# Two node stages regrouped: 160 consecutive nodes per partition, X added by TensorE, normalised rows not stored

## The chip, the cores and the metric

One NeuronCore of a Trainium2 chip runs the whole program as one launch. The metric is the device time of one execution in microseconds (us); lower is better. The engines are TensorE (PE, and PEld for its weight loads), VectorE (DVE), ScalarE (ACT), GpSimd (POOL) and SyncE (SP). SP issues most of the plain DMAs, POOL the indirect ones and a few plain ones.

## The reference, cut to what matters

A graph network of two layers on 20,000 nodes of 256 channels and 10,000 edges. Every block has the form x + block(layernorm(x)). The change touches the end of layer 1: the node part of its graph block, and the choice of the nodes that its feed-forward block works on.

```python
x = x + gat(_layernorm(x), src, dst)            # L0_gnn
x = x + mixture_of_experts(_layernorm(x))       # L0_ffn
# L1_gnn, on h = layernorm(x); h0 = h[:, :64], h1 = h[:, 64:].reshape(n, 64, 3)
sc0, sc1 = h0 @ Wsc0, einsum('ncx,cd->ndx', h1, Wsc1)
o0, o1 = B0 @ WB0 + sc0, einsum('ncx,cd->ndx', B1, WB1) + sc1   # B0, B1: from the edges' messages
n0 = (o0 - mean(o0, 0)) * rsqrt(var(o0, 0) + eps) * gamma0 + beta0
n1 = o1 * (rsqrt(mean(sum(o1 * o1, -1) / 3, 0) + eps) * gamma1)
x = x + concat([n0, n1.reshape(n, 192)], -1)
# L1_ffn, on h = layernorm(x)
weights = h @ wr + br
kept = the 9999 nodes with the largest weights
y[kept] = (gelu(h[kept] @ w1 + b1) @ w2 + b2) * weights[kept]
x = x + h + y                                   # y is zero for the others
```

## The kernel before

All sums of messages lie in a DRAM array D, the node rows in a DRAM array X (20,480 rows of 1 KB, 480 of them padding), and the result is built in `out`. The program runs stage after stage with a barrier between them. A stage is one block of five instruction streams that wait for each other on semaphores. The edge, routing, expert (`moe`) and message stages come first and are not touched. Then come:

- **stage_node_sums** (`ns`), 40 tiles of 512 nodes, written as a hardware loop over pairs of tiles. SP loads a tile of X (`rows_of`: node j*128+p goes to partition p, so a tile is 512 pieces of 1 KB). DVE takes mean and variance (L180, L185), ACT the root (L192), DVE subtracts and scales into `xn`, the 64 scalar channels (L1352) and the 192 vector channels regrouped by component (L1353). PE transposes `xn` (L1856), ACT copies it to `xt` (L1835), PE multiplies by `w_sc` (L1864) and adds D by a product with the identity (L1866; D is loaded by POOL, L1780), ACT copies the sum to `o`, which stays in SBUF for all nodes (L1840), and DVE takes statistics over the nodes (L1812).
- **stage_norm_factors** (`nf`): a factor and a shift for each channel.
- **stage_node_update** (`nu`), again 40 tiles in pairs: ACT scales `o` into `nt` (L1990), PE transposes it back (L2010), DVE adds it to the loaded rows of X (L2031, L2032), takes statistics (L180, L185), normalises into `xn` (L201), takes the product with `wr` (L2044) and adds rows and `xn` into `base` (L2050). SP stores `xn` to XN (L1962), then `base` to `out` (L1964), then issues the load of X for two tiles on (L1954); it does these in this order and waits before each store.
- **stage_select** (`se`): a search by bits for the threshold, and a slot for each kept node, from its rank in node order (`order`, L2161 to L2167).
- **stage_ffn** without experts (`mod`): 16 blocks of 640 kept nodes. POOL gathers their rows of `out` and of XN (L1071) three blocks ahead, PE transposes the XN rows (L1290) and multiplies (L1281 to L1283), DVE splits values in two (L1242, L1253, L1254) and adds (L1194, L1217), POOL scatters into `out` (L1081).

Of the kernel before, what the change touches and what calls it, by code (L numbers as in the profile page):

```python
# [47 lines left out]
FAR = 3.0e38  # L48
GAT_IN = HEADS + C
# [894 lines left out]
def stage_ffn(nc, d, s, psum, moe):  # L944
# [20 lines left out]
    with Stage(nc, tag) as m:  # L965
        tab = [m.sb(f"tab{r}", [P, FT, 2], I32) for r in range(R)] if moe else []
        rows = [m.sb(f"rows{r}", [P, FT, C]) for r in range(R)]
        xn = [m.sb(f"xn{r}", [P, FT, C]) for r in range(2 if moe else R)]
        NX = len(xn)
# [43 lines left out]
        with nc.Block() as block:  # L1013
# [37 lines left out]
            def _(pool):  # L1051
                if moe:
                    pool.memset(zeros[:, :, :], 0.0).then_inc(zeros_made, 1)
                for t in rows + ([] if moe else xn):
                    pool.memset(t[:, :, :], 0.0).then_inc(zeroed, 1)  # L1055
# [4 lines left out]
                def gather(i, k):  # L1060
# [8 lines left out]
                    for j in range(FT):  # L1069
                        for t, src in ((rows[r], d["X"] if moe else d["base"]),) + (() if moe else ((xn[r], d["XN"]),)):  # L1070
                            pool.indirect_dma_start(  # L1071
                                out=t[:, j, :], out_offset=None, in_=src,
                                in_offset=bass.IndirectOffsetOnAxis(ap=entry(i, k, j, 0), axis=0),
                                bounds_check=NP - 1, oob_is_err=False).then_inc(rows_in[r], 16)
# [90 lines left out]
            def _(dve):  # L1165
# [19 lines left out]
                def normalise(k):  # L1185
                    ln_apply(dve, chain, deviation, rows[k % R], mv[:, k % 2], sd[:, k % 2], xn[k % 2], FT, xn_ready)
# [11 lines left out]
                def finish(k):  # L1198
# [15 lines left out]
                    else:  # L1214
                        wait(dve, loaded[r].add())
# [5 lines left out]
                def body(i):  # L1221
                    for k in range(M):
# [4 lines left out]
                        if at_start(i, k) or at_start(i, k - 1):  # L1227
                            chain.skip(FINISH)
                            if not moe:
                                loaded[(k - 2) % R].skip()  # L1230
                        else:
                            steps = finish(k - 2)
                        if moe and not last_block:
                            statistics(k + 1)
                        for j in range(FT):
# [9 lines left out]
                            if j == 2 and moe and not last_block:  # L1245
# [16 lines left out]
                if moe:  # L1262
                    statistics(0)
                    normalise(0)
# [9 lines left out]
            def _(pe):  # L1274
                tt, th, tr = turned.writer(), hidden.writer(), result.writer()
                xn_in, w1_in, w2_in, x_in, h_in = Tally(xn_ready), Tally(w1_split), Tally(w2_split), Tally(x_split), Tally(h_split)
                loaded = [Tally(rows_in[r], 16 * FT * 2) for r in range(R)]
# [9 lines left out]
                def turn(k, j):  # L1287
                    bank = turned.take(pe, tt)
                    for c in range(2):
                        last = pe.transpose(bank[:, c * P:(c + 1) * P], xn[k % NX][:, j, c * P:(c + 1) * P], s.ident[:, :])  # L1290
# [24 lines left out]
                def body(i):  # L1315
                    for k in range(M):

                        wait(pe, xn_in.add() if moe else loaded[k % R].add())
# [14 lines left out]
                all_rounds(pe, body, tt, th, tr, x_in, h_in, *((xn_in, w1_in, w2_in) if moe else loaded))  # L1333
# [407 lines left out]
def stage_node_sums(nc, d, s, psum):  # L1741


    with Stage(nc, "ns") as m:
        rows, dd, xn = ([m.sb(f"{n}{b}", [P, G, C]) for b in range(2)] for n in ("rows", "dd", "xn"))
        xt = [m.sb(f"xt{b}", [P, 2, GR]) for b in range(2)]
        w_sc = m.sb("w_sc", [P, 2, P])
        st, mv, sd = m.sb("st", [P, 2, G, 6]), m.sb("mv", [P, 2, G, 2]), m.sb("sd", [P, 2, G])
        w_in, rows_in, dd_in = m.sem("w_in"), m.sems("rows_in"), m.sems("dd_in")
        own, stats_ready, sd_ready, xn_ready = (m.sem(n) for n in ("own", "stats_ready", "sd_ready", "xn_ready"))  # L1750
        passed = m.sems("passed", 3)
        on_act = m.banks("on_act", 0, 8, psum)
        with nc.Block() as block:
            @block.sync
            def _(sp):
                sp.dma_start(w_sc[:, :, :], d["w_sc"]).then_inc(w_in, 16)
                used = Tally(xn_ready)

                def body(i):
                    for b in range(2):  # L1760
                        g = i * 2 + b

                        wait(sp, used, 1)
                        used.add()
                        sp.dma_start(rows[b][:, :, :], rows_of(d["X"], g * GR, G)).then_inc(rows_in[b], 16)

                rounds(sp, NG // 2, body, used)

            @block.gpsimd
            def _(pool):  # L1770
                summed = Tally(on_act.full, 2)

                def body(i):
                    for b in range(2):
                        g = i * 2 + b


                        wait(pool, summed, 1 - b)
                        hold(pool, passed[2])
                        pool.dma_start(dd[b][:, :, :], rows_of(d["D"], g * GR, G)).then_inc(dd_in[b], 16)  # L1780
                    summed.add(4)

                rounds(pool, NG // 2, body, summed)

            @block.vector
            def _(dve):
                chain, deviation, loaded = Tally(own), Tally(sd_ready), [Tally(rows_in[b], 16) for b in range(2)]
                kept, turned = Tally(on_act.empty), Tally(on_act.full)

                def body(i):  # L1790
                    for b in range(2):
                        wait(dve, loaded[b].add())
                        ln_stats(dve, chain, passed[0], rows[b], st[:, b], mv[:, b], G, stats_ready)
                    for b in range(2):

                        wait(dve, turned, 6 - 2 * b)
                        hold(dve, passed[0])
                        ln_apply_planar(dve, chain, deviation, rows[b], mv[:, b], sd[:, b], xn[b], G, xn_ready)
                    turned.add(8)
                    if isinstance(i, int):  # L1800
                        kept.skip(8)
                    else:
                        o_stats(i - 2)

                def o_stats(i):
                    for b in range(2):
                        g = i * 2 + b

                        wait(dve, kept.add(6 if b == 0 else 2))
                        hold(dve, passed[0])  # L1810
                        for k in range(2):
                            dve.bn_stats(s.ost[:, k, bass.ds(g, 1), :].rearrange("p a n -> p (a n)"), s.o[:, k, bass.ds(g * GR, GR)])  # L1812

                rounds(dve, NG // 2, body, chain, deviation, kept, turned, *loaded, lead=2)
                for k in (2, 1):
                    o_stats(NG // 2 - k)

            @block.scalar
            def _(act):
                stats, read = Tally(stats_ready), on_act.reader()  # L1820

                def body(i):
                    for b in range(2):
                        ln_deviation(act, stats, mv[:, b], sd[:, b], s.eps, sd_ready)
                    if isinstance(i, int):
                        read.skip(8)
                    else:
                        empty(i - 1)

                def empty(i):  # L1830

                    for b in range(2):
                        for k in range(2):
                            bank = on_act.get(act, read)
                            act.activation(xt[b][:, k, :], bank[:, :], ACT.Copy).then_inc(on_act.empty, 1)  # L1835
                    for b in range(2):
                        for k in range(2):
                            bank = on_act.get(act, read)
                            hold(act, passed[1])
# [550 lines left out]
```

## Time and profile before

| | us |
|---|---|
| median of 3 runs | 3662.81 |
| lowest and highest | 3651.82, 3663.49 |
| the profiled execution | 3651.06 |
| its span, first to last instruction | 3649.4 |
| ns stage, first DMA issue to that of nf | 2344.7 to 2605.9 |
| nu stage, first DMA issue to that of se | 2615.7 to 2996.0 |
| se stage | 2996.0 to 3127.5 |
| mod stage | 3127.5 to the end |

Over the whole span PE is busy for 76%, DVE for 70%, ACT for 42% and POOL for 38%. Starts in the rows are us from the start of the span.

### The profile page before, as it was taken

Reading aid. Unit: us, or ns where it says so; the run is one execution under the profiler, and the core shown is the slowest. Engines: PE = TensorE matmul, PEld = TensorE weight load, DVE = VectorE, ACT = ScalarE, POOL = GpSimd, SP = SyncE. Lnnn points to the kernel's source line nnn. Section 1 sums busy time; section 2 is a strip of 40 time slices with the busy share of each in tenths; the row PEclk is TensorE's granted clock in tenths of the full one; section 3 lists DMA queues with packets and bytes.
Section 4 is the critical chain, followed back from the end, with each engine's and each line's share of the span. In section 5 each row is a group of like instructions: output and inputs, shape, how many; then the busy total and the mean of one; then the engine's idle time right before and its main releaser. Section 6 shows DMA issues by size and latency. Waiting matters only on the chain. (4 is left out here: it accounts for less than half of the span.)

```text
span 3649.4 us, 55260 instructions
## 1 busy us (share of the span) xinstructions
PE 2763.0 (76%) x18076; PEld 2444.0 (67%) x18076; DVE 2564.7 (70%) x6251; ACT 1539.5 (42%) x3190; POOL 1381.6 (38%) x1263
## 2 busy tenths in 40 slices
PE   6773887199999999999994898488511114699998
PEld 5652332099999999999994666366411114699998
DVE  6763455178888888888884777499788878455554
ACT  4652554144445444454443777244211110244443
POOL 7676255623433434334324453111000000545552
PEclk9886888599999999999997999699755556799999
DMA  8642687212121221212102232155355550112220
GB/s 249 190 106 82 165 164 137 71 53 69 50 67 59 74 75 54 84 58 73 33 19 86 93 100 84 59 179 169 121 172 168 166 164 1 57 54 69 68 68 29
DMA packets 230724, 350.08 MB, mean 96 GB/s; under 512 B 66456, under 2 KB 173450, under 8 KB 227840
## 3 DMA queue, kind: packets, MB, share of 16 engines
q1 hardware_dynamic: 168912, 192.22, 18.4%
q0 software_dynamic: 60944, 133.56, 12.2%
q10 hardware_dynamic: 624, 21.18, 1.7%
q8 instruction: 137, 2.24, 0.3%
q14 instruction: 107, 0.88, 0.1%
HBM read 239.28 MB, written 152.74 MB: 107 GB/s over the span
## 5 line engine op out<-in xcount | busy, mean ns | idle before, releaser
L1281 PE MATMUL bank<-moe_w_high,moe_h_high 128*128 128x256 f32 x1600 | 467.3, 292 | 14.2 <-DVE moe_h_low L1254 12.1
L1282 PE MATMUL bank<-moe_w_low,moe_h_high 128*128 128x256 f32 x1600 | 454.8, 284 | 0.0
L1283 PE MATMUL bank<-moe_w_high,moe_h_low 128*128 128x256 f32 x1600 | 454.7, 284 | 0.0
L1148 ACT ACTIVATE moe_h_raw<-bank,moe_b 128x320 f32<-128x320 f32 x640 | 335.4, 528 | 221.7 <-PE bank L1283 216.2
L1081 POOL DMA_INDIRECT scratch_X<-moe_rows,moe_tab x200 | 220.0, 1100 | 538.9 <-DVE moe_rows L1217 490.2
L1281 PE MATMUL bank<-moe_x_high,moe_w_high 128*128 128x320 f32 x1280 | 396.6, 310 | 6.0 <-DVE moe_w_low L1178 6.0
L1282 PE MATMUL bank<-moe_x_low,moe_w_high 128*128 128x320 f32 x1280 | 396.2, 310 | 0.0
L1283 PE MATMUL bank<-moe_x_high,moe_w_low 128*128 128x320 f32 x1280 | 396.2, 309 | 0.0
L1071 POOL DMA_INDIRECT moe_rows<-scratch_X,moe_tab x200 | 259.9, 1299 | 237.3 <-DMA moe_tab<-scratch_moe_table 182.2
L1281 PEld LDWEIGHTS bank<-moe_w_high,moe_h_high 128*128 128x128 f32 x1600 | 309.1, 193 | 20.2 <-DVE moe_h_low L1254 16.4
L1282 PEld LDWEIGHTS bank<-moe_w_low,moe_h_high 128*128 128x128 f32 x1600 | 309.4, 193 | 0.0
L1283 PEld LDWEIGHTS bank<-moe_w_high,moe_h_low 128*128 128x128 f32 x1600 | 308.8, 193 | 0.0
L2010 PE MATMUL bank<-ident,nu_nt 128*128 128x128 f32 x320 | 72.0, 418 | 285.0 <-ACT nu_nt L1990 285.0
L1254 DVE TENSOR_TENSOR moe_h_low<-moe_h_raw,moe_h_high 128x640 fp32r<-128x640 f32 x320 | 264.1, 825 | 11.0
L1152 ACT ACTIVATE moe_y<-bank,moe_tab 128x256 f32<-128x256 f32 x200 | 95.0, 475 | 396.9 <-PE bank L1283 396.9
L2010 PEld LDWEIGHTS bank<-ident,nu_nt 128*128 128x128 f32 x320 | 64.9, 225 | 291.8 <-issue 287.3
L1281 PEld LDWEIGHTS bank<-moe_x_high,moe_w_high 128*128 128x128 f32 x1280 | 241.1, 188 | 6.4 <-DVE moe_w_low L1178 6.4
L1282 PEld LDWEIGHTS bank<-moe_x_low,moe_w_high 128*128 128x128 f32 x1280 | 241.2, 188 | 0.0
L1283 PEld LDWEIGHTS bank<-moe_x_high,moe_w_low 128*128 128x128 f32 x1280 | 240.9, 188 | 0.0
L723 POOL DMA_INDIRECT scratch_moe_table<-rt_entry,rt_slot x160 | 160.7, 1004 | 174.7 <-PE bank L894 75.2
L1253 DVE CAST moe_h_high<-moe_h_raw 128x640 fp32r<-128x640 f32 x320 | 166.5, 520 | 71.9 <-ACT moe_h_raw L1148 67.1
L1055 POOL MEMSET mod_rows<- 128x1280 f32 x4 | 4.5, 1167 | 532.1 <-POOLq L155 532.1
(380 smaller groups left out, 7931.6 us busy)
## 6 DMA issues: line engine op xcount, KB each, us to landing
rt_rows<-scratch_X SPq DMA_DIRECT2D x40, 512.0 KB, 12.3
scratch_D<-moe_zeros SPq DMA_DIRECT2D x40, 512.0 KB
ns_rows<-scratch_X SPq DMA_DIRECT2D x40, 512.0 KB, 4.0
ns_dd<-scratch_D POOLq DMA_DIRECT2D x40, 512.0 KB
nu_rows<-scratch_X SPq DMA_DIRECT2D x40, 512.0 KB, 4.7
scratch_XN<-nu_xn SPq DMA_DIRECT2D x40, 512.0 KB
out<-nu_base SPq DMA_DIRECT2D x40, 512.0 KB
moe_w_raw<-in_moe_w SPq DMA_DIRECT2D x16, 1024.0 KB
```

The source lines that it names most:

```text
L723: pool.indirect_dma_start(out=d["moe_table"], out_offset=bass.IndirectOffsetOnAxis(ap=slot[:, t:t + 1], axis=0), in_=entry[:, t, :], in_of ...
L1055: pool.memset(t[:, :, :], 0.0).then_inc(zeroed, 1)
L1071: pool.indirect_dma_start(out=t[:, j, :], out_offset=None, in_=src, in_offset=bass.IndirectOffsetOnAxis(ap=entry(i, k, j, 0), axis=0), bou ...
L1081: pool.indirect_dma_start(out=DST, out_offset=bass.IndirectOffsetOnAxis(ap=entry(i, k, j, 0), axis=0), in_=rows[r][:, j, :], in_offset=Non ...
L1148: act.activation(h_raw[:, f % RING, half * HF:(half + 1) * HF], bank[:, 0:HF], fn, bias=b1[q][:, f:f + 1]).then_inc(hidden.empty, 1)
L1152: act.activation(y[k % 2][:, j, :], bank[:, 0:C], ACT.Copy, scale=entry(i, k, j, 1).bitcast(F32)).then_inc(result.empty, 1)
L1253: then(dve.tensor_copy(h[0][:, f, :], h_raw[:, f % RING, :]))
L1254: dve.tensor_tensor(h[1][:, f, :], h_raw[:, f % RING, :], h[0][:, f, :].bitcast(F32), ALU.subtract).then_inc(h_split, 1)
L1281: pe.matmul(out, a[0][sa], b[0][sb], start=start, stop=False)
L1282: pe.matmul(out, a[0][sa], b[1][sb], start=False, stop=False)
L1283: return pe.matmul(out, a[1][sa], b[0][sb], start=False, stop=stop)
L2010: last = pe.transpose(bank[:, o:o + P], nt[b][:, k, j * P:(j + 1) * P], s.ident[:, :])
```

## The change

Both node stages work on 125 partitions instead of 128, and partition p holds the 160 consecutive nodes from 160p on. A tile is four of them in each partition (500 nodes, a piece of 4 KB per partition), 40 tiles in all, with the loops written out and three buffers for the loads. In `ns` ACT makes the 192 vector channels of `xn` by a scale and a bias, DVE still the 64 scalar ones. In `nu` PE adds X in PSUM (a product of the identity with the rows, then the transposes of `nt` as products with the identity, into the same place); DVE takes statistics and the product with `wr` from PSUM, the latter before normalising (with `wr` less its mean, scaled by 1/deviation at the end); ACT makes `base` from PSUM with one scale and one bias per row. Nothing is stored to XN. `se` writes for each node a mean and a factor, and `mod` gathers those 8 bytes beside the row of `out` and restores the normalised row on DVE. `order` becomes a scan along a partition and a one-column product. `nf` loses two small statistics.

```diff
+def spans(dram, n):
+    return dram[0:N, :].rearrange("(p t) c -> p t c", p=ROWS)[:, n * GN:(n + 1) * GN, :]
 # stage_node_sums
+                for n in range(NG):
+                    if n >= NR:
+                        sp.wait_ge(scalars_ready, n - NR + 1)
+                        sp.wait_ge(vectors_ready, n - NR + 1)
+                    sp.dma_start(rows[n % NR][0:ROWS, :, :], spans(d["X"], n)).then_inc(rows_in[n % NR], 16)
...
+                for n in range(NG + 4):        # DVE
+                    if n < NG:
+                        statistics(n)
+                    if 0 <= n - 1 < NG:
+                        scalars(n - 1)         # reciprocal, off, 4 x 64 channels of xn
+                    if 0 <= n - 4:
+                        batch_statistics(n - 4)
...
+                    for j in range(GN):        # ACT, vectors(n)
+                        last = act.activation(xn[n % NX][0:ROWS, j, H1:C].rearrange("p (x c) -> p x c", x=3), planar(rows[n % NR][0:ROWS, j, :]), ACT.Identity,
+                                              bias=off[b][0:ROWS, j:j + 1], scale=sd[b][0:ROWS, j:j + 1])
 # stage_node_update
+                for n in range(NG + 2):        # SP
+                    if n < NG:
+                        if n >= NR:
+                            sp.wait_ge(added, n - NR + 1)
+                        sp.dma_start(rows[n % NR][0:ROWS, :, :], spans(d["X"], n)).then_inc(rows_in[n % NR], 16)
+                    if n == 0:
+                        sp.dma_start(wr[:, :], d["wr"]).then_inc(w_in, 16)
+                        sp.dma_start(d["out"][N:NP, :], d["X"][N:NP, :]).then_inc(pad_out, 16)
+                    if n >= 2:
+                        q = n - 2
+                        sp.wait_ge(base_ready, q + 1)
+                        sp.dma_start(spans(d["out"], q), base[q % NB][0:ROWS, :, :]).then_inc(base_out[q % NB], 16)
...
+                        act.wait_ge(factors_ready, q + 1)     # ACT, q = n - 2, after nt(n) and the root of n - 1
+                        for j in range(GN):
+                            last = act.activation(base[q % NB][0:ROWS, j, :], sum_at(q, j), ACT.Identity,
+                                                  bias=off[q % 2][0:ROWS, j:j + 1], scale=grow[q % 2][0:ROWS, j:j + 1])
+                        last.then_inc(base_ready, 1)
...
+                    for j in range(GN):        # PE, after rows_in and nt_ready
+                        pe.matmul(out, s.ident[0:ROWS, 0:ROWS], rows[n % NR][0:ROWS, j, :], start=True, stop=False)
+                        pe.matmul(out[:, 0:H1], nt[n % 2][:, 0, js], s.ident[:, 0:H1], start=False, stop=False)
+                        pe.matmul(vec[:, 0, :], nt[n % 2][:, 0, js], s.ident[:, H1:P], start=False, stop=False)
+                        last = pe.matmul(vec[:, 1:3, :], nt[n % 2][:, 1, js], s.ident[:, :].rearrange("p (x c) -> p x c", x=2), start=False, stop=True)
+                    last.then_inc(added, 1)
...
+                for n in range(NG + 1):        # DVE
+                    if n < NG:
+                        statistics(n)          # waits for added, n
+                    if n >= 1:
+                        factors(n - 1)
+                    if n < NG:
+                        dots(n)
 # stage_ffn, mod
-                for t in rows + ([] if moe else xn):
+                for t in rows + mk:
                     pool.memset(t[:, :, :], 0.0).then_inc(zeroed, 1)
...
+                    for j in range(FT):        # DVE, normalise(k + 1) in block k, and once ahead of block 0
+                        ins = dve.tensor_scalar(xn[k % 2][:, j, :], rows[r][:, j, :], mk[r][:, j, 0:1], mk[r][:, j, 1:2], ALU.subtract, ALU.mult)
```

## Rows read from the trace of the kernel before

**Rows 1.** Busy time by stage: stretch, length, busy us (instructions), clock, DMA share, GB/s.

```profile
core 0: us, PE busy (x) PEld busy (x) DVE busy (x) ACT busy (x) POOL busy (x), PEclk, DMA share, GB/s
2344.00:2606.00 262.00, 199.98 (x1120) 150.16 (x1120) 231.77 (x760) 97.60 (x200) 30.12 (x40) 0.88 0.52 161
...
2616.00:2998.00 382.00, 72.04 (x320) 64.94 (x320) 320.37 (x1244) 70.29 (x120) 0.00 (x0) 0.55 0.51 166
...
3110.00:3649.00 539.00, 491.41 (x3704) 488.92 (x3702) 269.78 (x380) 218.78 (x497) 279.43 (x248) 0.95 0.19 58
```

**Rows 2.** DVE groups of the ns stage, 2380 to 2580 us.

```profile
L1353 DVE TENSOR_SCALAR ns_xn<-ns_rows,ns_mv,ns_sd 128x192 f32<-128x192 f32 x134 | 70.8, 528 | 0.0
...
L1812 DVE BATCH_NORM_STATS2 ost<-o x68 | 42.0, 686 | 0.0
```

**Rows 3.** Waits of the nu stage: who waited for whom, us, times, longest.

```profile
PE bank L2010 <- ACT nu_nt L1990: 285.0, 20, 15.7
DVE nu_rows L2031 <- DMA nu_rows<-scratch_X: 36.4, 39, 5.3
```

**Rows 4.** Timeline of nu: start, us, engine, what; idle before it and releaser.

```profile
2962.29 1.41 DVE L180 BATCH_NORM_STATS2 nu_st<-nu_rows 128x6 f32<-128x256 f32 x4
...
2964.15 0.18 DVE L198 RECIPROCAL nu_sd<-nu_sd 128x4 f32<-128x4 f32 x1
...
2964.36 1.38 DVE L201 TENSOR_SCALAR nu_xn<-nu_rows,nu_mv,nu_sd 128x256 f32<-128x256 f32 x4
2964.74 2.93 ACT L1990 ACTIVATE nu_nt<-o,shift,factor 128x512 f32 x4 [0.19 <-issue]
...
2973.62 0.37 SPq L1964 DMA_DIRECT2D out<-nu_base  x1
2974.20 0.39 SPq L1954 DMA_DIRECT2D nu_rows<-scratch_X  x1
...
2978.78 0.22 DVE L2031 TENSOR_TENSOR nu_rows<-nu_rows,bank 128x64 f32<-128x64 f32 x1 [0.26 <-DMA nu_rows<-scratch_X]
```

**Rows 5.** One stretch of the se stage: two weight loads of 1 MB alone.

```profile
3003.00:3004.00 1.00, 0.23 (x2) 0.15 (x1) 0.62 (x4) 0.00 (x0) 0.00 (x0) 0.50 1.02 418
```

**Rows 6.** ACT groups of the message stage, by form.

```profile
L1493 ACT ACTIVATE ms_xn<-ms_rows,ms_off,ms_sd 128x192 f32<-128x192 f32 x80 | 51.2, 640 | 0.0
...
L1513 ACT ACTIVATE ms_u<-bank,ms_kc 128x512 f32<-128x512 f32 x20 | 15.6, 778 | 5.0 <-PE bank L1696 5.0
...
L1513 ACT ACTIVATE ms_u<-bank,ms_kc 128x80 f32<-128x80 f32 x1 | 0.4, 418 | 0.2 <-PE bank L1696 0.2
```

**Rows 7.** PE timeline at the start of ns.

```profile
2367.70 2.05 PE L1864 MATMUL bank<-ns_xt,ns_w_sc 128*128 128x512 f32 x2 [5.45 <-ACT ns_xt L1835]
2369.54 1.91 PE L1866 MATMUL bank<-ident,ns_dd 128*128 128x128 f32 x8
2371.25 1.06 PE L1864 MATMUL bank<-ns_xt,ns_w_sc 128*128 128x512 f32 x2
2372.14 1.05 PE L1866 MATMUL bank<-ident,ns_dd 128*128 128x128 f32 x8
2373.03 1.02 PE L1864 MATMUL bank<-ns_xt,ns_w_sc 128*128 128x512 f32 x2
```

**Rows 8.** Timeline of se, the first call of order.

```profile
3046.91 0.24 DVE L2161 CAST se_h<-se_eq 128x160 bf16<-128x160 f32 x1
...
3049.53 0.30 DVE L2170 TENSOR_SCALAR se_pos<-se_pos,se_room 128x160 f32<-128x160 f32 x1
```

**Rows 9.** Timeline of mod: its start, and DVE and POOL in one block.

```profile
3131.88 4.49 POOL L1055 MEMSET mod_xn<- 128x1280 f32 x4
...
3445.02 1.00 POOL L1071 DMA_INDIRECT mod_xn<-scratch_XN,table  x1 [0.30 <-issue]
...
3451.11 0.48 DVE L1194 SCALAR_TENSOR_TENSOR mod_y<-mod_b,table,mod_y 128x256 f32<-128x256 f32 x1
...
3453.72 0.49 DVE L1194 SCALAR_TENSOR_TENSOR mod_y<-mod_b,table,mod_y 128x256 f32<-128x256 f32 x1 [2.13 <-ACT mod_y L1152]
```

More of the change, by code:

```diff
@@ L1069, in gather @@
                     for j in range(FT):
-                        for t, src in ((rows[r], d["X"] if moe else d["base"]),) + (() if moe else ((xn[r], d["XN"]),)):
+                        for t, src in ((rows[r], d["X"] if moe else d["base"]),) + (() if moe else ((mk[r], d["factors"]),)):
                             pool.indirect_dma_start(
@@ L1755, in _ @@
             def _(sp):
[L1756 to L1767, printed above, removed]
+                for n in range(NG):
[4 more added lines that the diff above has]
+                    if n == 0:
+                        sp.dma_start(w_sc[:, :, :], d["w_sc"]).then_inc(w_in, 16)
@@ L1769, in _ @@
             @block.gpsimd
             def _(pool):
[L1771 to L1783, printed above, removed]
+                for n in range(NG):
+                    if n >= ND:
+                        pool.wait_ge(summed, n - ND + 1)
+                    pool.dma_start(dd[n % ND][0:ROWS, :, :], spans(d["D"], n)).then_inc(dd_in[n % ND], 16)
@@ L1785, in _ @@
             @block.vector
             def _(dve):
[L1787 to L1816, printed above, removed]
+                chain = Tally(own)
@@ new lines, in then, with statistics @@
+                def then(ins):
+                    ins.then_inc(own, 1)
+                    wait(dve, chain.add())
+                def statistics(n):
+                    b = n % 2
+                    dve.wait_ge(rows_in[n % NR], 16 * (n // NR + 1))
+                    for j in range(GN):
+                        last = dve.bn_stats(st[b][0:ROWS, j, :], rows[n % NR][0:ROWS, j, :])
+                    then(last)
+                    if n >= 2:
+                        dve.wait_ge(vectors_ready, n - 1)
+                    for j in range(GN):
+                        last = dve.bn_aggr(mv[b][0:ROWS, j, :], st[b][0:ROWS, j, :])
+                    last.then_inc(stats_ready, 1)
@@ L1893, in _ @@
                 dve.wait_ge(c_in, 48)
-                g, n = N // GR, N % GR
-                for k in range(2):
-                    last = dve.bn_stats(s.ost[:, k, g, :], s.o[:, k, g * GR:g * GR + n])
-                then(last)
                 for k in range(2):
@@ L2054, in then, with statistics @@
                     wait(dve, chain.add())
-                xr = Tally(xn_ready)
-                rounds(dve, NG // 2, body, chain, deviation, read, xr, base_gone, *loaded, *old)
+                def statistics(n):
+                    dve.wait_ge(added, n + 1)
+                    for j in range(GN):
+                        last = dve.bn_stats(st[n % 2][0:ROWS, j, :], sum_at(n, j))
+                    then(last)
+                    for j in range(GN):
+                        last = dve.bn_aggr(s.mv[0:ROWS, n * GN + j, :], st[n % 2][0:ROWS, j, :])
+                    last.then_inc(stats_ready, 1)
```

347 lines of the change are left out of this document (181 added, 166 removed).

## The prediction

> **What bounds the kernel now.** I read the busy times by stage first [rows 1]. In the two stages that the change rewrites, PE is not the limit: in ns DVE is busy for 231.77 of 262 us, in nu for 320.37 of 382, while PE works 72.04 us in nu at a mean granted clock of 0.55, that is mostly at the lower of its two levels, 1.2 GHz. In ns the largest DVE group is the regrouping of 192 channels at 528 ns, followed by the statistics over nodes at 686 ns [rows 2]. The waits of nu say the same from the other side: PE waits 285.0 us for nt, which ACT holds back until DVE has emptied the banks, and DVE waits only 36.4 us for the loads of X, 0.9 us a time [rows 3]. So today both stages run at DVE's pace, 261.2 us for ns (6.5 per tile) and 380.3 us for nu (9.5 per tile), first issue to the next stage's first issue. In mod PE is busy for 491.41 of 539 us and DVE for half; what hangs on the path there is the start.
>
> DMA is not the limit now: the engines are half busy in both stages (0.52 and 0.51). That is the number to watch, since the change alters how each transfer is cut.
>
> **The new cycle in nu, step by step.** SP issues, in this order, the load of tile n, the store of base n-2, the load of n+1. The store waits for base n-2, so the load of n+1 stands behind that wait, although its buffer has long been free. Base n-2 needs the factors of n-2, which DVE makes after the statistics of n-1, and those need PE's sum of n-1. PE then needs the load for sum n+1. So a ring runs over two tiles: sum n-1, statistics, factors, base n-2, store and load, sum n+1. The other tile in between runs a ring of its own. The prices of the ring:
>
> - Statistics from start to the reciprocal: 2964.15 - 2962.29 = 1.86 us. The reciprocal to the next instruction 0.21, and two more operations of that size 0.4. That is 2.5 [rows 4]. The statistics now read PSUM. No row here shows that, and DVE's work per tile would be under 320.37 / 40 = 8.0 us even if nothing were taken from it.
> - Base: four ACT operations of 256 elements from PSUM with scale and bias. Between 418 ns at 80 elements and 778 at 512 [rows 6], 256 lie at 565 ns; four without overlap are 2.26 us.
> - Store and load: before, the store was issued at 2973.62, the load behind it at 2974.20, and its data let DVE go at 2978.78: 5.16 us [rows 4]. Two transfers of 524,288 B at 166 GB/s / 0.51 = 325 GB/s [rows 1] are 3.23 us of that; 1.9 stay as a fixed part.
> - The new transfers are 125 pieces of 4 KB, 512,000 B. Every transfer that the DMA rows here price has 128 partitions, which sixteen engines share equally. 125 pieces can't be shared equally by sixteen; the most engines that can share them equally are five. The ends are sixteen engines with at most 8 pieces each (nothing lost) and five. One engine moves 418 / 16 = 26.1 GB/s when all are busy [rows 5]. Over five, a transfer takes 512,000 / 130.6 GB/s = 3.9 us; over sixteen, 1.2. I take five, because equal shares are all that these transfers have shown. Store and load then take 7.8 us of data and 1.9 fixed.
> - PE's sum per node column: one product of 256 columns and three of 128 or 64, the latter priced like 128. At the higher level 512 columns take 0.89 us and 128 columns 0.89 / 4 = 0.22; at the lower 1.84 and 0.43 [rows 7]. That gives 4 x (0.44 + 0.66) = 4.4 us or 4 x (0.92 + 1.29) = 8.8 us a tile. After an idle time of 5.45 us, PE worked for 3.55 us at the lower level before the higher came [rows 7]. A ring of 10 us per tile leaves PE idle for a similar time, so I take 3.55 us slow (1.8 us worth of the 4.4) and 2.6 fast: 6.2.
> - Two handovers between engines at 0.1.
>
> Sum: 2.5 + 2.26 + 9.7 + 6.2 + 0.2 = 20.9 us for two tiles, 10.4 a tile. Store and load alone fill five engines for 7.8 of these, so they fit. The stage: the first two sums are done about 20 us after the first issue (two loads 1.9 + 7.8 queue up, a slow sum of 8.8), then 19 rings, 397, then base, its store and the barrier, 11. That is 428 against 380.3: **+48**. DVE loses most of its work in nu, and the ring gives it back as idle time.
>
> On how a transfer is shared out, the Trainium skill, "DMA: Bandwidth & Descriptors", section "Why a DMA increments its semaphore by 16 and not by 1", speaks against this change: a transfer issued by SP or ACT runs on the largest number of engines, up to sixteen, that divides the slowest dimension on both sides, and 100 partitions get ten. No run so far shows it for 125. By it the sum would be the one above, by an even share the one of the third rival; it also says that some plain copies issued by GpSimd use all sixteen.
>
> **The new cycle in ns.** The load of n+3 waits for both halves of xn n. DVE makes the factors of n+2 only after the statistics of n+3, and ACT needs them for the vector half of n+2. Ring over two tiles: load 1.9 + 3.9, and 1.2 for the share of D's transfer (POOL issues it; spread over sixteen it is 512,000 / 418 GB/s, and 1.2 on average too if it moves from five to five), statistics 1.86, reciprocal and offset 0.4, two handovers 0.2, four ACT operations of 192 regrouped channels at 640 ns [rows 6] 2.56. Sum 12.0, or 6.0 a tile. The engines stay below: ACT 97.60 / 40 + 2.56 = 5.0, PE 199.98 / 40 = 5.0, DVE 231.77 / 40 - 4 x 0.53 = 3.7 [rows 1, 2]. The stage: three loads queue up, 13.6, then 5.0 to the second xn, 19 rings 228, and 7.5 for the last transposes, products, copies and statistics: 254 against 261.2, **-7**. Without the contention it is 10.8 and -30.
>
> **The rest.** Where mod starts, the clearing of xn (4.49 us, ahead of the first gather) goes, clearing mk is priced at 0.1, and a first normalising comes in, five of the subtractions of which four take 1.38 us [rows 4, 9]: 1.8. Net -2.6; ends -4.4 (hidden) and 0. In each of the 16 blocks the same 1.8 us goes into a DVE idle time of 2.13 us; the last gather of that block was issued at 3445.02 and normalising starts after 3451.11 [rows 9], so it waits for nothing. If that cover were gone it would be 16 x 1.8 = 29 us. POOL issues as many gathers as before. In se, `order` took 3049.53 - 3046.91 = 2.62 us, twice [rows 8]; a third goes, -1.8 (ends 0 and -5.2). The new operations at the start of se stand ahead of the wait for constants, and the store of mean and factor is done long before mod. nf loses 0.3. Together **-4.7**. The removed stores of XN cost nothing now, as DMA was half idle.
>
> **Sum.** +48 - 7 - 4.7 = +36 us on the profiled execution's 3651.06 (its span plus 1.7 around it). That execution stands 12 us below the median of the runs, 3662.81, where most runs are; I set the sum on the median: 3699, less 3 for the one run that is as low as the profiled one: 3696. What a measurement here can tell from no change is about 0.3%, 11 us.
>
> **Rivals.**
> 1. PE at the lower level throughout, 8.8 a sum: the ring is 23.5, nu 478, in all +85, 3748. For it: the clock of 0.55 in nu now [rows 1]. Against it: PE would then work 8.8 of 11.8 us, and in ns, with 5.0 of 6.5, the clock was 0.88.
> 2. PE at the higher level throughout, 4.4: ring 19.1, nu 394, in all about +2, no change, 3665. Against it: gaps of 5 us between sums.
> 3. The other side: 125 pieces spread evenly. Store and load are 1.9 + 2.4, gaps stay under 3 us and PE at 4.4; ring 13.7, nu 15 + 260 + 8 = 283 (-97), ns bound by ACT and PE at 5.0, 218 (-43): in all -145, 3518; with slow sums -110. The price decides from seven engines on: with 39.2 / k us of data a ring of 19.0 (no change in all) needs k = 6.6. For it: nothing in these rows forbids an uneven share. Against it: none shows one.
>
> **How the numbers follow.** Five engines and a mixed clock 0.62, their own range 3660 to 3735 (no contention in ns at one end, a sum near 8 at the other); rival 1 0.14; rival 2 0.10; rival 3 0.12; 0.02 for others. The range 3640 to 3745 takes in the first three and leaves out rival 3 and the tails. Slower: 0.60 + 0.14 = 0.74. Same: 0.10. Faster: 0.12 + 0.02 of the first case's tail + 0.02 for others = 0.16.
>
> **What would show it.** In the profile after, the time from issue to landing of the loads of X should rise from 4.6 us [rows 4] to about 7 in ns and 9 in nu; if it stays below 5, the five engines are wrong and rival 3 holds. nu should show sums 10.4 us apart, with PE waiting for the load of X, not for nt, and DVE idle for half the time; ns 6.0 a tile, with DVE's statistics waiting for X. The granted clock in nu should lie between 0.6 and 0.8. The prediction is wrong if nu is below 380 us.

## The result and the profile after

The changed kernel takes 3789.59 us (median of 4 runs, 3785.67 to 3791.19), the kernel before 3657.86 (4 runs, 3651.82 to 3663.49): a ratio of 1.0355, 95% interval 1.034 to 1.0371. It is slower, as forecast, but by 132 us and not by 36; 3789.59 lies above the predicted range. The profiled execution has a span of 3786.1 us against 3649.4.

The span is cut as in the prediction, at SP's first issue of each stage (in ns the first load of X, in mod the first clearing by POOL); all in us:

| part | before | predicted | after |
|---|---|---|---|
| stages ahead of ns (unchanged) | 2344.2 | 2344.2 | 2350.6 |
| ns | 261.6 | 254 | 291.8 |
| nf | 9.8 | 9.5 | 9.8 |
| nu | 380.3 | 428 | 487.6 |
| se | 131.5 | 129.7 | 128.2 |
| mod | 521.9 | 519.3 | 518.1 |

For ns before the prediction had 261.2, which is 0.4 less. The first line is scatter: in the runs below, whose code ahead of ns is that of the kernel before or of the changed one, ns starts between 2340.55 and 2354.06 us. nf, se and mod came out within 1.5 us. So nearly all of the miss is in the two rewritten stages: +59.6 us in nu and +37.8 in ns, against the forecast.

The windows by stage of the kernel after, columns as in [rows 1]:

```profile
core 0: us, PE busy (x) PEld busy (x) DVE busy (x) ACT busy (x) POOL busy (x), PEclk, DMA share, GB/s
2350.60:2642.40 291.80, 196.94 (x1120) 149.32 (x1120) 163.29 (x640) 175.83 (x360) 21.07 (x40) 0.90 0.49 142
2652.20:3139.80 487.60, 244.30 (x1280) 219.80 (x1280) 140.28 (x765) 144.46 (x280) 0.00 (x0) 0.70 0.24 86
3268.00:3786.00 518.00, 476.52 (x3616) 474.76 (x3616) 279.35 (x448) 218.75 (x497) 273.84 (x248) 0.96 0.14 41
```

DVE's work in nu fell from 320.37 to 140.28 us [rows 1], and yet the stage is 107 us longer. PE, the busiest engine, works for half of it. The DMA share fell too, from 0.51 to 0.24: a reader who takes a low mean share for a free resource is misled here, since the mean is over sixteen engines.

The waits of the kernel after, first in ns and then in nu (us in all, times, longest):

```profile
DVE ns_st L1798 <- DMA ns_rows<-scratch_X: 125.0, 39, 22.5
...
DVE nu_st L2045 <- PE bank L2031: 325.9, 40, 17.0
...
PE bank L2028 <- DMA nu_rows<-scratch_X: 229.8, 32, 11.8
```

In nu PE no longer waits for nt, as in [rows 3], but for the load of X; all else waits behind it. In ns it is DVE's statistics that wait for X: 22.5 us ahead of the first tile, 2.7 us for each of the others. Both are the waits that the prediction named.

The timeline of nu after, over one period of two tiles (start, us, engine, what; idle before it and releaser):

```profile
2789.60 1.42 DVE L2045 BATCH_NORM_STATS2 nu_st<-bank 125x6 f32<-125x256 f32 x4 [16.77 <-PE bank L2031]
...
2791.80 1.94 ACT L2012 ACTIVATE nu_base<-bank,nu_off,nu_grow 125x256 f32<-125x256 f32 x4
...
2793.76 0.27 SPq L1985 DMA_DIRECT2D out<-nu_base  x1
...
2794.08 0.34 SPq L1978 DMA_DIRECT2D nu_rows<-scratch_X  x1
2794.40 1.42 DVE L2045 BATCH_NORM_STATS2 nu_st<-bank 125x6 f32<-125x256 f32 x4 [1.25 <-PE bank L2031]
...
2798.55 0.27 SPq L1985 DMA_DIRECT2D out<-nu_base  x1
2798.87 0.72 SPq L1978 DMA_DIRECT2D nu_rows<-scratch_X  x1
2805.81 1.22 PE L2028 MATMUL bank<-nu_rows,ident 125*125 125x256 f32 x2 [11.45 <-DMA nu_rows<-scratch_X]
...
2812.88 1.43 DVE L2045 BATCH_NORM_STATS2 nu_st<-bank 125x6 f32<-125x256 f32 x4 [14.95 <-PE bank L2031]
2813.57 0.70 PE L2028 MATMUL bank<-nu_rows,ident 125*125 125x256 f32 x2 [0.73 <-DMA nu_rows<-scratch_X]
```

The predicted ring can be read off it: statistics at 2789.60, the store of base at 2793.76, the load behind it at 2794.08, its data at PE at 2805.81, statistics again at 2812.88. That is 23.28 us against the 20.9 of the forecast, and over the stage it is 23.9: the statistics of tile 1 start at 2670.41, those of tile 39 at 3123.96, 19 rings later. The ring shown is one of the shortest. From statistics to store each of the nineteen takes 4.16 us, from store to sum 11.8 to 12.8, 12.05 in the mean; the sum, from PE's first product to the statistics, takes 7.0 to 8.9 us, 7.66 in the mean, since it starts cold, that is, at the lower of PE's two clock levels. Three of the nineteen are at that level throughout, as here:

```profile
2995.74 1.22 PE L2028 MATMUL bank<-nu_rows,ident 125*125 125x256 f32 x2 [11.66 <-DMA nu_rows<-scratch_X]
...
3004.62 1.42 DVE L2045 BATCH_NORM_STATS2 nu_st<-bank 125x6 f32<-125x256 f32 x4 [16.96 <-PE bank L2031]
```

One thing was not foreseen: the two rings go in step. The other ring's store and load stand at 2798.55 and 2798.87, its sum follows the first with 0.7 us of idle time, and the long idle time, 11.45 us, stands ahead of every second sum only.

In ns, the timeline shows one load and the statistics that wait for it (three loads are drawn together in the second row):

```profile
2500.74 1.40 DVE L1798 BATCH_NORM_STATS2 ns_st<-ns_rows 125x6 f32<-125x256 f32 x4 [2.51 <-DMA ns_rows<-scratch_X]
...
2505.17 13.00 SPq L1775 DMA_DIRECT2D ns_rows<-scratch_X  x3
...
2513.49 1.41 DVE L1798 BATCH_NORM_STATS2 ns_st<-ns_rows 125x6 f32<-125x256 f32 x4 [2.31 <-DMA ns_rows<-scratch_X]
```

The load issued at 2505.17 lets the statistics go at 2513.49: 8.3 us, where 7.0 were priced with D's share; the mean over the stage is 8.8. From the first statistics at 2361.38 to the last at 2619.73 it is 6.62 us a tile, against 6.0.

In mod the timeline of POOL answers to [rows 9]: clearing mk takes 0.24 us where clearing xn took 4.49.

```profile
3268.00 4.48 POOL L1063 MEMSET mod_rows<- 128x1280 f32 x4 [646.69 <-POOLq L158]
3272.41 0.24 POOL L1063 MEMSET mod_mk<- 128x10 f32 x4
```

### The profile page after: what moved, and what is told of

The parts are those of the page before. It is cut to its first block and busy times, and to the rows that moved or that the text cites. A ratio compares the mean times of both kernels' runs of the same rounds, so it can differ in the third digit from the quotient of the medians.

```text
span 3786.1 us, 54991 instructions
## 1 busy us (share of the span) xinstructions
PE 2939.2 (78%) x19036; PEld 2601.4 (69%) x19036; DVE 2341.3 (62%) x5730; ACT 1691.8 (45%) x3510; POOL 1367.5 (36%) x1263
## 5 line engine op out<-in xcount | busy, mean ns | idle before, releaser
L1291 PEld LDWEIGHTS bank<-moe_w_high,moe_h_high 128*128 128x128 f32 x1600 | 308.1, 193 | 20.2 <-DVE moe_h_low L1265 16.4
L2028 PE MATMUL bank<-nu_rows,ident 125*125 125x256 f32 x320 | 129.5, 494 | 230.1 <-DMA nu_rows<-scratch_X 229.8
L2045 DVE BATCH_NORM_STATS2 nu_st<-bank 125x6 f32<-125x256 f32 x160 | 56.9, 418 | 325.9 <-PE bank L2031 325.9
L2028 PEld LDWEIGHTS bank<-nu_rows,ident 125*125 125x125 f32 x320 | 62.9, 244 | 236.9 <-DMA nu_rows<-scratch_X 236.9
```

The source lines that it names most:

```text
L1291: pe.matmul(out, a[0][sa], b[0][sb], start=start, stop=False)
L2028: pe.matmul(out, s.ident[0:ROWS, 0:ROWS], rows[n % NR][0:ROWS, j, :], start=True, stop=False)
L2045: last = dve.bn_stats(st[n % 2][0:ROWS, j, :], sum_at(n, j))
```

## Experiments

Theory A: a transfer of 125 pieces runs on five DMA engines, and the loads stand behind base in SP's order; both together set the pace. Against it: the order alone (B), or that PE's clock does it (C). Times in the headings are of the whole kernel; where the number of runs is given it is their median, the others were run once. In the traces whose ns is that of the changed kernel, ns takes 286.8 to 299.4 us, and in those whose nu is, nu takes 485.4 to 488.5; differences within these ranges mean nothing.

**1. The transfers cut into 112 and 13 pieces: 3593.52 us** (4 runs, 3588.1 to 3595.89; ratio to the kernel before 0.9823, 0.9806 to 0.9839). 112 can be shared equally by sixteen engines. All three transfers were edited so, and the waits count both parts; ns:

```
-sp.dma_start(rows[n % NR][0:ROWS, :, :], spans(d["X"], n)).then_inc(rows_in[n % NR], 16)
+for a, z in ((0, 112), (112, 125)):
+    sp.dma_start(rows[n % NR][a:z, :, :], spans(d["X"], n)[a:z]).then_inc(rows_in[n % NR], 16)
...
-dve.wait_ge(rows_in[n % NR], 16 * (n // NR + 1))
+dve.wait_ge(rows_in[n % NR], 32 * (n // NR + 1))
```

> The changed kernel, with each 125-piece transfer that SP issues (the loads of X in ns and nu, the stores of base in nu) cut into two, of 112 and of 13 pieces: 112 can be shared equally by sixteen engines, 13 by thirteen, so that the busiest engine has 8 pieces in place of 25. Order of SP, rings and waits stay. Theory (equal shares, so five engines): store and load lose about 7 us per ring in nu, sums stay warmer (4.4 to 7.0 us), the pair of tiles takes 13 to 16 us in place of 23.3 and nu 280 to 330 us in place of 488; ns is then held by PE at about 5 us a tile, 215 to 230 in place of 292. In all 3510 to 3565 us. Rival (the order of SP and the length of the ring set the time, not the transfers): two more DMA issues per load and store, 3780 to 3810.

ns fell from 291.8 to 223.0 us, as expected. nu fell from 487.6 to 356.7, which is 131 us, but not to the 280 to 330 expected, so the whole is 28.5 us above the range. One period of SP and DVE in nu of this kernel:

```profile
2774.18 0.77 SPq L1988 DMA_DIRECT2D out<-nu_base  x2
...
2774.99 1.35 SPq L1980 DMA_DIRECT2D nu_rows<-scratch_X  x2
...
2780.50 1.21 PE L2031 MATMUL bank<-nu_rows,ident 125*125 125x256 f32 x2 [6.16 <-DMA nu_rows<-scratch_X]
```

From the store's issue to the sum it is 6.3 us in place of 12.05; the ring is 17.4 us (sums start cold at 2763.13 and 2780.50). What was expected too low is the rest: the four issues of a ring and a sum that starts cold after 6 us of idle time (6.9 us at 2763.13). So the order alone (B) is not the cause.

**2. The same number of transfers, cut into 96 and 29: 3862.53 us.** The edit is that of experiment 1 with the cut at 96.

> The same number of transfers as with 112 and 13, but cut at 96 and 29. 96 can be shared equally by sixteen engines (6 pieces each), 29 is prime, so by one engine only. Theory: the busiest engine has up to 35 pieces in place of 25, a transfer takes 1.4 times its 4.6 us, and the kernel gets slower than with 125 pieces: nu +60 to +110, ns +25 to +50, in all 3850 to 3960 us. Rival (two smaller transfers in flight are what helps, wherever their pieces go): like the cut at 112, 3510 to 3600.

Slower than uncut: ns 346.4 us, nu 511.8. That two smaller transfers help by themselves is ruled out; what counts is how their pieces divide. nu rose by 24 us, less than the 60 to 110 expected, ns by 55, a little more than its 25 to 50. The trace shows why nu rose so little. A store and a load take some 13.8 us from the store's issue to the sum, 1.7 more than the 12.05 uncut. But here the two rings go half a period apart, and PE waits ahead of every sum:

```profile
PE bank L2031 <- DMA nu_rows<-scratch_X: 224.1, 39, 13.1
```

These 39 idle times are 224.1 / 39 = 5.7 us in the mean and no longer 11.45 ahead of every second sum, and the sums take 6.9 us and not 7.66. The ring is 24.9 us, 1.0 more, which over 19 rings is 19 of the 24.

**3. Only ns cut into 112 and 13: 3720.70 us.**

> Only the loads of X in ns are cut into 112 and 13 pieces; nu keeps 125. Theory: ns falls from 292 to 215 to 230 us (PE's 4.9 us of work a tile is next), nu stays at 480 to 495; in all 3715 to 3735. Rival (ns waits for the load because three loads share the queues with the transfer of D, at whatever cut): ns stays at 280 to 300, in all 3780 to 3800.

ns 227.3, nu 487.0. The two stages don't touch each other, and D's transfer, which POOL issues and which was left at 125, does not hold ns.

**4. Single transfers measured: 3893.34 us.** Ahead of nf, SP issues and waits:

```
+for k in (128, 128, 125, 125, 124, 124, 120, 120, 112, 112, 100, 100, 96, 96, 29, 29, 13, 13):
+    sp.dma_start(probe[0:k, :, :], d["X"][0:k * 160, :].rearrange("(p t) c -> p t c", p=k)[:, 0:GN, :]).then_inc(probe_in, 16)
+    sp.wait_ge(probe_in, ...)
```

> The changed kernel with a measurement put ahead of nf: SP issues single loads of 4 KB pieces from X, each alone and waited for, two each of 128, 125, 124, 120, 112, 100, 96, 29 and 13 pieces, and then stores to out of 128, 125 and 112, which nu overwrites. Read is the time from one issue to the next. Theory (the largest number of engines up to sixteen that divides the pieces): pieces on one engine 8, 25, 31, 8, 7, 10, 6, 29, 1, so about 3.2, 5.8, 6.8, 3.2, 3.0, 3.5, 2.9, 6.4 and 2.1 us: 13 pieces fewer than 125 cost half, and 29 pieces cost more than 125. Rival (uneven shares are made): the time falls evenly with the size from 3.2 to 2.1 us, 125 like 128. The kernel gets 80 to 130 us longer by the measurement itself.

Some of SP's issues in the timeline (128 twice, 125 twice, 29 twice, 13 twice); the next issue starts when the transfer has landed:

```profile
2638.99 0.35 SPq L1910 DMA_DIRECT2D nf_probe<-scratch_X  x1
...
2642.72 0.34 SPq L1910 DMA_DIRECT2D nf_probe<-scratch_X  x1
...
2646.16 0.27 SPq L1910 DMA_DIRECT2D nf_probe<-scratch_X  x1
...
2652.80 0.27 SPq L1910 DMA_DIRECT2D nf_probe<-scratch_X  x1
...
2706.18 0.22 SPq L1910 DMA_DIRECT2D nf_probe<-scratch_X  x1
...
2712.77 0.22 SPq L1910 DMA_DIRECT2D nf_probe<-scratch_X  x1
2719.70 0.30 SPq L1910 DMA_DIRECT2D nf_probe<-scratch_X  x1
...
2721.67 0.30 SPq L1910 DMA_DIRECT2D nf_probe<-scratch_X  x1
```

From all 24 issues, us from one to the next, mean of two:

| pieces of 4 KB | 128 | 125 | 124 | 120 | 112 | 100 | 96 | 29 | 13 |
|---|---|---|---|---|---|---|---|---|---|
| engines that share them equally | 16 | 5 | 4 | 15 | 16 | 10 | 16 | 1 | 13 |
| pieces on one engine | 8 | 25 | 31 | 8 | 7 | 10 | 6 | 29 | 1 |
| load | 3.6 | 6.7 | 7.7 | 4.4 | 3.6 | 4.0 | 3.5 | 6.8 | 2.0 |
| store | 2.7 | 6.1 | | | 3.1 | | | | |

The time goes with the pieces on one engine and not with the size: 29 pieces take as long as 125, and 120 take two thirds of 125. Only equal shares fit this; experiment 5 counts the five engines in another way. All loads but 13 pieces took 0.4 to 1.2 us longer than expected, 125 took 6.7 against 5.8. The DMA share during one load of 125 pieces:

```profile
2652.80:2659.62 6.82, 0.00 (x0) 0.00 (x0) 0.00 (x0) 0.00 (x0) 0.00 (x0) 0.50 0.24 75
```

If five engines carry it, each is busy for 0.24 x 16 / 5 x 6.82 = 5.2 us, where the data at the full rate is 3.9.

**5. The load of n+1 ahead of the store of n-2, transfers uncut: 3626.52 us.**

```
-for n in range(NG + 2):
+for n in range(NG + 3):
...
-    if n >= 2:
-        q = n - 2
+    if n >= 3:
+        q = n - 3
         sp.wait_ge(base_ready, q + 1)
```

> The changed kernel with one thing moved: in nu SP issues the load of tile n+1 ahead of the store of base n-2 (stores lag by three tiles in place of two), all transfers still of 125 pieces. Theory (five engines, and the loads stand behind base in SP's order): the ring through base and store is gone, and nu then goes at the pace of the five engines alone, two transfers of 4.5 to 4.9 us a tile: 9.0 to 9.8 us in place of 11.65, nu 370 to 420 in place of 488, in all 3670 to 3725 us. PE still waits for the load of X, by 2 to 4 us a tile. Rival (SP's order holds nothing): 3780 to 3800. Second rival (the order was all of it, the transfers spread anyway): nu under 300, below 3600.

nu 339.1 us: below the 370 to 420 expected, but far from the 225 that experiment 6 reaches. Its window over 200 us of nu:

```profile
2700.00:2900.00 200.00, 145.95 (x823) 131.56 (x821) 86.89 (x475) 91.20 (x177) 0.00 (x0) 0.84 0.32 131
```

131 GB/s at a DMA share of 0.32, which is 5.1 of sixteen engines, each at 131 / 5 = 26.2 GB/s, the rate of [rows 5]. Two transfers in 1,024,000 / 131 = 7.8 us: kept full, the five engines take the predicted 3.9 us a transfer. My expectation was too high because it took the 4.5 to 4.9 of transfers that are waited for. Both halves of A hold a share: without the ring through base the five engines are the limit.

**6. Both: cut into 112 and 13, and the load ahead: 3457.51 us** (4 runs, 3450.8 to 3461.73; ratio to the kernel before 0.9447, 0.9432 to 0.9463).

> Both: all transfers of 125 pieces cut into 112 and 13, and in nu the load of n+1 issued ahead of the store of n-2. Theory: with neither five engines nor the ring left, nu is held by PE's own work, 4.4 us a tile at the higher level of its clock, 6.8 where it starts cold, or by the transfers, about 3.4: nu 195 to 290 us in place of 356 with the cut alone, ns as with the cut, 222. In all 3430 to 3530 us. Rival (with the cut, PE or the issue of four transfers a tile already holds nu): 3585 to 3600, as with the cut alone.

nu 225.4 us, 5.6 a tile, ns 223.1. PE is busy for 187 of the 225 us of nu at a clock of 0.96. With the transfers spread and out of the ring, the change is worth what its own operations promise.

**7. PE kept busy with eleven idle products after each even sum: 3767.38 us.**

```
-DEPTH = 4
+DEPTH = 3
...
+if n >= 2 and n % 2 == 0:
+    for _ in range(11):
+        pe.matmul(s.banks[:, 6, 0:512], s.ident[:, :], s.o[:, 0, 0:512], start=True, stop=True)
```

> The changed kernel, with PE given idle work: after each even sum of nu eleven products of 512 columns (about 9.8 us at the higher level, into a bank that nobody reads; the ring of banks is three deep in place of four to free it), which fall into the idle time of 11.45 us ahead of each odd sum. Nothing else is changed. Theory (the odd sum takes 7.0 us because PE starts it at the lower level): it falls to 4.4 to 4.8, the pair of tiles takes 20.9 in place of 23.3 us, nu 435 to 450 in place of 488, in all 3735 to 3755. Rival (the odd sum waits for pieces of its load, not for its clock): nu as it was, 3785 to 3800.

**8. The same with eight: 3789.95 us.**

> As the run with eleven idle products, with eight (22 became 9.6 us long there, so these are 7.0 us): there they still ran when the load landed, so part of the gain was hidden. Theory (the odd sum is 7.0 us long for its cold start alone): odd sums 4.4 to 4.8, the pair of tiles 20.7 to 21.5, nu 435 to 450, in all 3735 to 3755. Rival (the clock falls anyway in the 4 us of idle time that are left ahead of the load): nu 475 to 490, 3775 to 3795.

An odd sum in each, from PE's first product to DVE's statistics, eleven products first:

```profile
2824.78 0.60 PE L2028 MATMUL bank<-nu_rows,ident 125*125 125x256 f32 x2
...
2829.35 1.43 DVE L2048 BATCH_NORM_STATS2 nu_st<-bank 125x6 f32<-125x256 f32 x4 [10.26 <-PE bank L2031]
```

```profile
2807.78 1.21 PE L2028 MATMUL bank<-nu_rows,ident 125*125 125x256 f32 x2 [4.54 <-DMA nu_rows<-scratch_X]
...
2814.88 1.42 DVE L2048 BATCH_NORM_STATS2 nu_st<-bank 125x6 f32<-125x256 f32 x4 [14.93 <-PE bank L2031]
```

With eleven, PE works until the load is there and the sum takes 4.6 us; with eight, 4.5 us of idle time are left, and it takes 7.1, as without them. So the cold start costs 2.5 us in this ring, as the theory says, and 3.0 in the mean (7.66 against 4.6), and the rival of the eight products holds: the clock falls in the idle time that is left. nu is 465.9 us with eleven, 488.1 with eight. The expected 435 to 450 was missed, since in the run with eleven the idle products ended only when the sum started, and the even sum ahead of them fell to the lower level after 2.2 us of idle time (6.1 us), as most even sums of this run do. Of nu's miss, C explains what the cold sums take beyond the 6.2 us forecast: 1.5 us a ring, 28 us.

**9. The two rings set apart: 3790.81 us.** The load of tile 2 waits once for the second sum:

```
+if n == 2:
+    sp.wait_ge(added, 2)
```

> The changed kernel with one more wait: SP holds the load of tile 2 in nu until PE's second sum is done, once. In the run of the change the two rings go in step: the store and load of one ring are issued 4.8 us behind those of the other, and the long idle time of PE stands ahead of every second sum only. The wait should set the second ring half a period off. Theory (store and load take 12.05 us in place of 9.7 because the other ring's pair is in the same five engines): apart they take 10.2 to 11, each sum starts after some 4 us of idle time and takes about 6, a ring 20.6 to 21.5 us, nu 435 to 465 in place of 488, in all 3735 to 3770. Rival (a transfer of 125 pieces takes 4.9 us by itself, and the step of the rings plays no part): nu 480 to 495, 3780 to 3800.

nu 484.0 us, as the rival says, but the run can't decide. The rings did start apart (stores at 2680.58, 2693.94, 2700.86, 2717.14), but the next store, at 2722.42, is only 5.3 us behind, and from there on they are in step, so they weren't apart long enough to price it. The next run prices it, and the theory falls there.

**10. Groups of transfers of 125 pieces measured: 3892.97 us.** As experiment 4, each group waited for as a whole:

```
+for what in ("L", "SL", "SL", "SLSL", "SLSL", "LLL", "LLL"):
...
+for k in (128, 128, 125, 125, 29, 29, 13, 13):
+    pool.dma_start(probe[1][0:k, :, :], ...).then_inc(pool_in, 16)
+    pool.wait_ge(pool_in, ...)
```

> A second measurement ahead of nf in the changed kernel, all with 125 pieces of 4 KB and each group waited for: SP issues one load; a store and a load, twice; store, load, store, load, twice; three loads, twice; then POOL issues single loads of 128, 125, 29 and 13 pieces, two each. Theory of the prediction (1.9 fixed and 3.9 us of data each): 5.8, 9.7, 17.5 and 13.6 us. By what single transfers took in the first measurement (2.0 fixed, 4.8 each): 6.7, 11.5, 21.1 and 16.4 us. The store and load of the run of the change, 12.05 us, and its four transfers, 19.8, lie between or above. POOL's loads: with all sixteen engines 125 pieces take as long as 128 and 29 less; with the rule for SP 125 take about 3.2 us longer than 128, and 29 as long as 125. The measurement itself adds 110 to 150 us.

The issues of SP: one load, then a store and a load twice, then the first store of each group of four transfers:

```profile
2629.09 0.25 SPq L1911 DMA_DIRECT2D nf_probe<-scratch_X  x1
2635.89 0.27 SPq L1914 DMA_DIRECT2D out<-nf_probe  x1
2636.21 0.34 SPq L1911 DMA_DIRECT2D nf_probe<-scratch_X  x1
2647.53 0.27 SPq L1914 DMA_DIRECT2D out<-nf_probe  x1
...
2659.19 0.27 SPq L1914 DMA_DIRECT2D out<-nf_probe  x1
...
2678.78 0.27 SPq L1914 DMA_DIRECT2D out<-nf_probe  x1
```

One load 6.80 us, a store and a load 11.64 and 11.66, two of each 19.59 (2659.19 to 2678.78). A store and load all alone take nearly the 12.05 of the ring in nu, so the other ring adds 0.4 us at most. Each further pair costs 19.59 - 11.65 = 7.9 us, 3.97 a transfer. What is left of the first pair is 11.65 - 7.94 = 3.7 us, not 1.9. Three loads take 14.8 us (2713.33 to 2728.11), between the 13.6 and 16.4 of the two theories: without a store 2.8 to 2.9 us are left over the data, for one load as for three.

POOL's issues, 128, 125 and 29 pieces, two each:

```profile
2728.39 0.56 POOL L1932 DMA_DIRECT2D nf_probe<-scratch_X  x1 [116.12 <-DMA nf_probe<-scratch_X]
2733.11 0.55 POOL L1932 DMA_DIRECT2D nf_probe<-scratch_X  x1 [4.17 <-DMA nf_probe<-scratch_X]
2737.18 0.54 POOL L1932 DMA_DIRECT2D nf_probe<-scratch_X  x1 [3.52 <-DMA nf_probe<-scratch_X]
2742.12 0.53 POOL L1932 DMA_DIRECT2D nf_probe<-scratch_X  x1 [4.40 <-DMA nf_probe<-scratch_X]
2746.94 0.51 POOL L1932 DMA_DIRECT2D nf_probe<-scratch_X  x1 [4.29 <-DMA nf_probe<-scratch_X]
2749.59 0.50 POOL L1932 DMA_DIRECT2D nf_probe<-scratch_X  x1 [2.14 <-DMA nf_probe<-scratch_X]
```

128 pieces take 4.7 and 4.1 us, 125 take 4.9 and 4.8, 29 take 2.65. POOL's transfers are not bound to five engines or one.

**11. The kernel before, with its loads of X in nu cut into 125 and 3: 3780.01 us.**

```
-sp.dma_start(rows[b][:, :, :], rows_of(d["X"], g * GR, G)).then_inc(rows_in[b], 16)
+for a, z in ((0, 125), (125, 128)):
+    sp.dma_start(rows[b][a:z, :, :], rows_of(d["X"], g * GR, G)[a:z]).then_inc(rows_in[b], 16)
```

> The kernel before, with one edit: its loads of X in nu are cut into 125 and 3 partitions. Nothing else of the change is in it. Theory: each load then takes some 3 to 5 us longer (25 of its pieces, in four parts of 1 KB, fall on each of five engines), of which DVE has little slack for the first of a pair and none for the second: nu 440 to 510 us in place of 380, in all 3715 to 3790 us. Rival (the shape of a transfer costs nothing, the new ring in nu does all): 3655 to 3670.

nu 496.5 us, 116 more, in a kernel that has nothing else of the change. DVE's wait for X answers to [rows 3]:

```profile
DVE nu_rows L2032 <- DMA nu_rows<-scratch_X: 147.2, 40, 8.9
```

It rose from 36.4 us to 147.2, by 111 of the 116.

**12. The loads of nu issued by POOL, uncut; ns cut as in 3: 3465.22 us** (4 runs, 3464.42 to 3472.73; ratio 0.9464, 0.9439 to 0.9489).

```
+@block.gpsimd
+def _(pool):
+    for n in range(NG):
+        if n >= NR:
+            pool.wait_ge(added, n - NR + 1)
+        pool.dma_start(rows[n % NR][0:ROWS, :, :], spans(d["X"], n)).then_inc(rows_in[n % NR], 16)
```

> The change with the loads of X in ns cut into 112 and 13 pieces, as in the run with ns alone, and in nu the loads issued by POOL, which has nothing else to do there, in place of SP: 125 pieces, uncut; the stores stay with SP, uncut. This takes the loads off the five engines (POOL's single load of 29 pieces took 2.7 us, SP's 6.8) and out from behind SP's wait for base. Theory: the five engines carry the stores, 3.9 to 4.9 us a tile, and a share of the loads, 8 of 125 pieces each; with PE's 4.4 to 4.7 us of work a tile nu goes at 5.5 to 6.5 us a tile, 225 to 275 us in place of 488, in all 3455 to 3510 us, like the run with both cuts and the load ahead (3457.51). Rival (transfers of POOL fall on the same five engines when they have 125 pieces): both again fill them, as with the load ahead alone, 7.8 us a tile, nu about 339, in all 3555 to 3580.

nu 233.1 us, at 0.95 of the clock and 180 GB/s: within the range, and within 8 us of the run with both cuts. The stores are still of 125 pieces on SP's queue; nobody waits for them soon.

## Why the prediction was right in its direction and wrong in its size

- **Five engines: right, and shown** (experiments 1, 2, 4, 5, 11). On the rule that the prediction cites from the Trainium skill, "DMA: Bandwidth & Descriptors", section "Why a DMA increments its semaphore by 16 and not by 1": the runs agree for 125, 124, 29 and 100 pieces issued by SP. They also agree that copies issued by GpSimd can use more (29 pieces 2.65 us from POOL, 6.8 from SP). The third rival, an even spread, fell with it; made true by the cut, its 3518 would have come out as 3593 (experiment 1), still on the faster side.
- **The ring of nu: right in its parts, too short by 3.0 us.** In the mean of the nineteen rings, statistics to store took 4.16 us where 4.9 were summed; store and load 12.05 where 9.7; the sum 7.66 where 6.2: 23.9 in place of 20.9, and 19 x 3.0 = 57 of the 59.6 us that nu missed by. Two terms were too small. The first and larger is the fixed part of store and load: "1.9 stay as a fixed part" was taken from a store and load of 128 pieces by calling 3.23 of their 5.16 us [rows 4] data at 325 GB/s [rows 1], and then carried over to transfers on five engines. The data term was right (3.97 us for each transfer that follows another, 7.8 for two in experiment 5). For the first pair the rest is 3.7 us, and the other ring's transfers add 0.4. A part of the error could be seen in the rows: the old pair was priced at 325 GB/s and the new one at the 418 / 16 of [rows 5]; at 418 GB/s the old pair's data would be 2.5 us, and 2.65 would be left. The second is the cold part of PE's sum: 1.8 us were added to the 4.4 for it, by the 3.55 us at the lower level in [rows 7]; in nu it cost 3.0 over the 4.6 of a warm sum.
- **The clock of PE in nu: right in the mean, 0.70, in the forecast 0.6 to 0.8, wrong in its pattern.** I had every sum start cold in part. In fact each odd sum starts cold (7.0 to 8.9 us) and each even one follows warm. The first two rivals, one level throughout, didn't come true, though three odd sums took 8.9 us, the time of a sum in the first.
- **ns: the sign was wrong.** The wait was the predicted one, DVE for X, but the load was priced too low: alone it takes 6.8 us and not 5.8 (experiment 10), by the same fixed part, and in ns 8.8 in the mean and not 7.0. The rest of the ring took 4.4 where 5.0 were summed, so the ring of 12.0 becomes 13.2, 6.6 a tile; 39 steps of 0.6 are 24 of the 37.8 us. How much of the 2.0 us between 6.8 and 8.8 is D's transfer, priced at 1.2, no run shows by itself. The rest, 14 us, lies at the two ends: the first statistics start 10.8 us after the first issue, and 22.7 us follow the start of the last, where 5.0 and 7.5 were summed.
- **The smaller parts: right.** mod won 3.8 us (2.6 predicted), se 3.3 (1.8). The normalising in mod's blocks stayed hidden, or 29 us would have shown.

In all: nu 59.6, ns 37.8, 6.4 of scatter ahead of them, less 2.4 for the rest, is 101 us, and the spans say 3786.1 - 3649.4 - 36 = 101.

What stays open is why a store and a load that are waited for take 3.7 us over their data, more than the 2.8 of a load alone, and why the sums stay cold for so different times. The runs show that the 3.7 us are there and that they vanish when the engines are kept full, not what the engines do in that time, beyond the 5.2 us for 3.9 us of data in experiment 4.

## What to carry to other kernels

Before choosing a number of partitions, ask how many DMA engines can share it equally: 125 gave five, and behind a mean DMA share of 0.24 stood five engines that the whole stage waited for. If the layout needs 125, cut the transfer at 112, or let an engine whose queue spreads it, POOL here, issue it. And let no load stand behind a store that waits for computed data: in nu the cut alone won 131 us, the order alone 148.5, both together 262.

## What the runs showed that I had not expected

- 120 pieces, eight on each of fifteen engines, take 4.4 us, and 128, eight on each of sixteen, 3.6.
- Two rings that share five engines fell into step, and did so again within two rings after they had been set apart (experiment 9); cut into 96 and 29 pieces they stayed half a period apart (experiment 2).
- In experiment 7 PE had worked without a break from 2786.92 to 2807.01, 20 us, was idle for 2.2, and fell to the lower level within the sum that followed; in experiment 8 a sum after 4.5 us of idle time was as slow as one after 11.45.
